# Causal attention with its scores recomputed with the keys on the partitions, and the scores for the row maximum still made of both key parts

## The chip, the cores and the metric

The kernel runs on one core of one Trainium2 chip. The metric is device time in microseconds (us), the median of several executions. PE is TensorE, DVE is VectorE, ACT is ScalarE, POOL is GpSimd.

## What is computed

Two batches of 2048 tokens with 256 features go through a half feed-forward block, causal attention with 16 query heads and 4 key/value heads of 64, and a second half feed-forward block. All arrays are fp32.

```python
x = x + 0.5 * ffn(layernorm(x), w_gate, w_up, w_down)     # silu(x wg) * (x wu), then wd; 768 hidden, int weights / 127
x = x + attn(layernorm(x), Wq, Wk, Wv, Wo)
x = x + 0.5 * ffn(layernorm(x), w_gate, w_up, w_down)

# attn, for each key/value head with its group of 4 query heads, after rotary embedding of q and k:
scores = einsum('bkgqd,bkpd->bkgqp', qg, k) * 64 ** -0.5
scores = where(causal, scores, -1e30)
probs = softmax(scores, axis=-1)
out = einsum('bkgqp,bkpd->bkgqd', probs, v)               # then out @ Wo
```

## The kernel before

One batch stays in SBUF (`res`). A batch runs feed-forward in 4 groups of 512 tokens, then attention in 4 passes (one per key/value head), then feed-forward again. A pass works on 16 query tiles of 128 tokens against the key tiles up to the diagonal, 136 blocks for each of the group's 4 heads. The passes are written as a plan: `AttentionPlan` (lines 80 to 253) gives each step of a pass a time, sorts the steps, and each engine walks the same list and issues its share of every step, waiting on semaphores whose counts come from the plan. There are three plans: `first` (projections ahead of the passes), `body` (run in a loop for passes 1 to 3 of a batch; its end projects the first tiles of the next head) and `last`.

The steps of a pass:

- PROJ (lines 977 to 991): q, k and v of one tile, into a score bank. DVE multiplies by the rotary tables (797, 799), POOL adds (527), ACT and POOL split the result into two fp32r parts (638, 639, 534, 537): the queries' parts lie above each other on the 128 contraction rows, and the keys stand in two matrices, each key part twice on the rows. Q and K (1000) turn them, so that the contraction lies on the partitions.
- S (1003 to 1018): scores of one head with the 128 queries on the partitions and up to 512 keys along the free dimension: two fp32r matmuls, one for each part of the keys, and a bf16 matmul that adds the causal mask on the diagonal block. Up to 4 chunks for a row of one head, 160 chunks a pass. Five PSUM banks (`score_bank`) go round.
- DVE takes the row maximum of each chunk (813, 816, 819), E (649 to 661) is ACT's exp with the negated maximum as its bias, and it accumulates the row sums.
- T (1019 to 1026): the probabilities have to have the keys on the partitions for the next product, so PE transposes each 128x128 block through two PSUM banks (`turn_bank`), and ACT or DVE copies it to SBUF (408).
- PV (1027 to 1045): the values of one key tile (128x64) are the weights, and the transposed probabilities of one head (128 columns) move. Two heads of a pair go to the two halves of the PSUM partitions.
- SUM, R, OT, Y: DVE makes the reciprocals of the row sums of 4 heads (834), POOL spreads them (553), PE turns them (1050), ACT copies (668), DVE multiplies the PV result by them (842), PE multiplies by the output weights (1058), DVE adds to `res` (854).

PE's queue is in order: a step whose wait is not met holds back all steps behind it. A matmul of plain fp32 is two instructions here (8704 for PV's 4352); fp32r and bf16 ones are one.

Of the kernel before, what the change touches and what calls it, by code (L numbers as in the profile page):

```python
# [17 lines left out]
F32 = mybir.dt.float32  # L18
F32R = mybir.dt.float32r
# [8 lines left out]
S_BANKS = 5  # L28
# [3 lines left out]
P_SLOTS = 9  # L32
STAGE_SLOTS = 4
ROW_SLOTS = 8
AHEAD = 4


EXP_LAG, TURN_LAG, VALUES_LAG, Y_LAG = (0.85, 1.6), (1.15, 1.6), (0.28, 1.2), (1.49, 1.17)
EXP_WORK, MAX_WORK = 0.19, 0.09
DVE_BIAS = 0.1  # L40


SCORES_SHARE, EXP_SHARE, SUM_AT, OT_LAG, PROJ_START = 1.0, 0.75, 1.05, 0.05, 0.5
RUN = 1

VALUES_ROWS, R_AT = 1.14, 0.65


PROJ_LAG = dict(PROJ=0.0, VAL=2.51, PART=2.99, Q=8, K=6.72)
NEXT_AT, NEXT_PAIR = 0.36, 1.8  # L50
LEAD = 1


class Counts:
# [3 lines left out]
    def __init__(self, engine, per_pass):  # L58
        self.engine = engine
        self.per_pass = per_pass  # L60
        self.before = {k: engine.alloc_register(f"before_{k}") for k in per_pass}
        self.value = [engine.alloc_register(f"count_{i}") for i in range(4)]
        self.n = 0

    def start(self, passes, counted=None):

        for k, n in self.per_pass.items():
            self.engine.reg_mul(self.before[k], passes, n)
            self.engine.reg_add(self.before[k], self.before[k], LEAD + (counted[k] if counted else 0))

# [9 lines left out]
class AttentionPlan:  # L80
# [3 lines left out]

    def __init__(self, which, tiles, heads, like=None):
        units = [(qt, pair) for qt in range(tiles) for pair in range(heads // 2)]
        self.units = units if which != "first" else []
        self.n_units = len(self.units)
        self.n_rows = 2 * self.n_units
        projected = {"first": range(AHEAD), "body": [*range(AHEAD, tiles), *range(AHEAD)], "last": range(AHEAD, tiles)}[which]
        self.tile_no = {t: i for i, t in enumerate(projected)}
        self.n_tiles = len(self.tile_no)

        start = [0.0]
        for g in range(self.n_rows):
            start.append(start[-1] + 0.84 + 0.22 * self.blocks(g // 2))

        def when(row):

            g = min(int(row), self.n_rows - 1)
            return start[g] + (row - g) * (start[g + 1] - start[g]) if self.n_rows else row

        timed = []  # L120
        for t in projected:

            at = when(heads * (t - AHEAD) + PROJ_START if t >= AHEAD else self.n_rows + NEXT_AT + NEXT_PAIR * (t // 2) + 0.3 * (t % 2))
            for kind, lag in PROJ_LAG.items():
                timed.append((at + lag, (kind, t)))
        for u in range(self.n_units):
            n = self.blocks(u)
            for g in (2 * u, 2 * u + 1):
                row = start[g + 1] - start[g]
                exp_at = start[g] + max(EXP_LAG[0] * row, EXP_LAG[1])  # L130
                turn_at = exp_at + max(TURN_LAG[0] * row, TURN_LAG[1])
                for c in range(self.chunks(g)):
                    part = row * (c + 0.5) / self.chunks(g)
                    timed += [(start[g] + SCORES_SHARE * part, ("S", g, c)), (exp_at + EXP_SHARE * part, ("E", g, c)), (turn_at + part, ("T", g, c))]
            values_at = turn_at + row + max(VALUES_LAG[0] * row, VALUES_LAG[1])
            timed += [(values_at + VALUES_ROWS * row * min((k // RUN + 0.5) * RUN / n, 1.0), ("PV", u, k)) for k in range(n)]
            qt, pair = self.units[u]
            if pair == heads // 2 - 1:

                ot_at = values_at + (VALUES_ROWS + OT_LAG) * row  # L140
                timed += [(exp_at + row * SUM_AT, ("SUM", qt)), (values_at + R_AT * row, ("R", qt)), (ot_at, ("OT", qt)),
                          (ot_at + max(Y_LAG[0] * row, Y_LAG[1]), ("Y", qt))]
        if which != "last":

            timed.append((max([at for at, s in timed if s[0] in ("OT", "VAL")]) + 0.01, ("MOVE",)))
        else:

            values_end = {s: at for at, s in timed}["PV", self.n_units - 2, tiles - 1]
            timed += [(start[-1] + 0.2, ("LN", 0)), (start[-1] + 1.0, ("LN", 1)), (values_end + 0.5, ("LN", 2))]
        timed.sort(key=lambda x: x[0])  # L150

        steps, held = [], []
        for _, s in timed:
            if s[0] == "PV":
                held.append(s)
                continue
            if s[0] in ("T", "OT", "MOVE"):
                steps += held
                held = []
            steps.append(s)  # L160
        self.steps = steps

        self.chunk_no = {s[1:]: i for i, s in enumerate(x for x in steps if x[0] == "S")}
        self.n_chunks = len(self.chunk_no)

        self.s_order = [("PROJ", s[1]) if s[0] == "PROJ" else s[1:] for s in steps if s[0] in ("PROJ", "S")]
        self.s_entry = {key: i for i, key in enumerate(self.s_order)}
        emptied = [("PROJ", s[1]) if s[0] == "VAL" else s[1:] for s in steps if s[0] in ("VAL", "E")]
        self.s_emptied = {key: i + 1 for i, key in enumerate(emptied)}
        self.n_s = len(self.s_order)  # L170

        self.t_entries = []

        work = {"E": ("act", EXP_WORK, 0.93e-3), "VAL": ("act", 0.2, 0), "PART": ("act", 0.7, 0), "Q": ("act", 0.5, 0), "R": ("act", 0.25, 0),
                "S": ("dve", MAX_WORK, 1.0e-3), "PROJ": ("dve", 0.9, 0), "K": ("dve", 0.33, 0), "OT": ("dve", 0.35, 0), "Y": ("dve", 0.35, 0),
                "SUM": ("dve", 0.3, 0)}
        done = {"act": -1e9, "dve": -1e9}
        for at, s in timed:
            w = self.width(*s[1:]) if s[0] in "EST" else 0
            if s[0] == "T":  # L180
                end = {"act": max(done["act"], at) + 0.07 + 0.8e-3 * w, "dve": max(done["dve"], at) + 0.07 + 1.0e-3 * w + DVE_BIAS}
                engine = like.t_engine[s] if like else min(end, key=end.get)
                self.t_entries.append((s, engine))
                done[engine] = end[engine]
            elif s[0] in work:
                engine, fixed, each = work[s[0] if s[0] != "K" or s[1] >= AHEAD else "Q"]
                done[engine] = max(done[engine], at) + fixed + each * w
            if s[0] in ("Q", "R") or (s[0] == "K" and s[1] < AHEAD):
                self.t_entries.append((s, "act"))
            elif s[0] in ("K", "Y"):  # L190
                self.t_entries.append((s, "dve"))
# [926 lines left out]
```

## Time and profile before

| | |
|---|---|
| median of 3 runs | 2608.16 us (2607.9 to 2608.38) |
| the profiled execution's span | 2604.8 us |
| PE busy | 2504.3 us, 96% |
| DVE busy | 1573.5 us, 60% |
| ACT busy | 1574.0 us, 60% |
| POOL busy | 486.8 us, 19% |
| attention, per batch | 1099.5 us (128.8 to 1228.3 in the first) |

The span is one execution, from its first to its last instruction; the median of the runs also has what lies around it, 3.4 us. Busy time counts an instruction from its start to its end; matmuls overlap in the array, so the time from start to start tells PE's pace better than the mean duration.

### The profile page before, as it was taken

What the parts mean: (1) busy time and instruction counts of PE and PEld (TensorE: products, weight loads), DVE (VectorE), ACT (ScalarE), POOL (GpSimd) and SP (SyncE); (2) the same over time, 40 slices, a digit from 0 to 9 for tenths busy, and PEclk for the clock granted to TensorE, in tenths of its full rate; (3) what the DMA queues carried; (4) which work ended last, traced back from release to release, by engine and by line L of the source; (5) the groups of instructions that cost most, each with busy time, mean ns of one, the idle gap of its engine ahead of it and who ended that gap; (6) DMA issues with size and microseconds to landing.
All of it is one profiled execution on the core that took longest, in us unless ns stands there. A gap on an engine that the chain in (4) does not pass through costs nothing.

```text
span 2604.8 us, 64141 instructions
## 1 busy us (share of the span) xinstructions
PE 2504.3 (96%) x19940; PEld 1868.6 (72%) x19940; DVE 1573.5 (60%) x3474; ACT 1574.0 (60%) x4307; POOL 486.8 (19%) x789
## 2 busy tenths in 40 slices
PE   6899999999999999999988999999999999999998
PEld 5767776777677777776866777767776777777767
DVE  4666655666466656665555666566665666566654
ACT  4466665666566656665434666656665666566653
POOL 4421003100311021100435210121003110211013
PEclk9999999999999999999999999999999999999999
DMA  4000000000000000000100000000000000000000
GB/s 126 1 2 2 2 2 3 2 2 2 2 2 2 2 2 2 2 2 2 49 18 1 2 2 2 2 3 2 2 2 3 2 2 2 2 2 2 2 1 33
DMA packets 11664, 18.70 MB, mean 7 GB/s; under 512 B 448, under 2 KB 10176, under 8 KB 11328
## 3 DMA queue, kind: packets, MB, share of 16 engines
q1 hardware_dynamic: 8448, 8.39, 1.0%
q0 software_dynamic: 1040, 3.67, 0.5%
q8 instruction: 186, 3.05, 0.5%
q10 hardware_dynamic: 1840, 2.36, 0.3%
q14 instruction: 150, 1.23, 0.2%
HBM read 10.22 MB, written 4.19 MB: 6 GB/s over the span
## 4 chain that ended last, share of the span: by engine, by line
PE 81%; issue 11%; POOL 5%; ACT 1%; DVE 1%; POOLq 0%; DVEq 0%; ACTq 0%
PE bank L1025 23%; PE bank L1042 22%; PE bank L1013 20%; PE bank L989 6%; PE bank L1058 4%; POOL split L509 4%; PE bank L1000 2%; PE bank L1017 1%; PE bank L1050 1%; ACT probs L658 1%; ACT probsT L408 1%; PE bank L927 0%; PE bank L945 0%; POOL rstd L503 0%; POOL stage L534 0%
## 5 line engine op out<-in xcount | busy, mean ns | idle before, releaser
L658 ACT ACTIVATE probs<-bank,neg_max 128x512 f32<-128x512 f32 (+3 forms) x1280 | 798.2, 631 | 340.2 <-DVE neg_max L819 276.4
L816 DVE TENSOR_REDUCE chunk_max<-bank 128x1 f32<-128x512 f32 (+2 forms) x1152 | 712.8, 621 | 416.8 <-PE bank L1013 234.7
L1013 PE MATMUL bank<-split 128*128 128x384 f32 (+2 forms) x2560 | 835.1, 410 | 0.0
L1025 PE MATMUL bank<-ident,probs 128*128 128x128 f32 x4352 | 735.0, 285 | 3.8 <-ACT probsT L408 2.1
L1042 PE MATMUL bank<-probsT,values 128*64 128x128 f32 x8704 | 673.0, 283 | 0.3
L408 ACT COPY probsT<-bank 128x512 f32<-128x512 f32 (+3 forms) x808 | 418.2, 519 | 374.3 <-PE bank L1025 365.7
L1042 PEld LDWEIGHTS bank<-probsT,values 128*64 128x64 f32 x8704 | 456.7, 136 | 214.2 <-issue 186.5
L1025 PEld LDWEIGHTS bank<-ident,probs 128*128 128x128 f32 x4352 | 467.9, 141 | 175.8 <-issue 121.8
L1013 PEld LDWEIGHTS bank<-split 128*128 128x128 f32 x2560 | 397.8, 193 | 26.9 <-ACT probs L658 5.2
L408 DVE COPY probsT<-bank 128x512 f32<-128x512 f32 (+3 forms) x472 | 290.6, 616 | 166.1 <-PE bank L1025 163.9
L527 POOL TENSOR_TENSOR rotated<-rope_a,rope_b 128x320 f32<-128x320 f32 x128 | 110.8, 865 | 829.9 <-DVE rope_b L799 829.9
L658 ACT ACTIVATION_READ_ACCUMULATOR probs<-bank,neg_max 128x1 f32 x1280 | 263.4, 206 | 0.0
L989 PE MATMUL bank<-wqkv,lnT 128*128 (+1 forms) x512 | 194.9, 507 | 17.9 <-issue 14.7
L553 POOL COPY recip_wide<-recip 128x256 f32<-128x256 f32 x128 | 51.0, 399 | 794.0 <-DVE recip L834 699.9
L509 POOL TENSOR_TENSOR split<-probsT,split 128x512 fp32r<-128x512 f32 x96 | 123.6, 1301 | 195.7 <-ACT split L612 195.7
L797 DVE TENSOR_TENSOR rope_a<-bank,cos_t 128x320 f32<-128x320 f32 x128 | 63.0, 492 | 144.6 <-PE bank L989 132.4
L1058 PE MATMUL bank<-wout,attnT 128*128 (+1 forms) x512 | 133.9, 384 | 8.0 <-ACT probsT L408 6.6
L534 POOL TENSOR_TENSOR stage<-rotated,stage 128x256 fp32r<-128x256 f32 x128 | 93.6, 731 | 219.5 <-ACT stage L639 219.5
L989 PEld LDWEIGHTS bank<-wqkv,lnT 128*128 128x128 f32 x512 | 91.9, 195 | 59.4 <-issue 23.9
L1000 PE MATMUL bank<-ident_r,stage 128*128 128x128 f32 x768 | 113.4, 260 | 6.7 <-POOL stage L537 3.0
L1017 PE MATMUL bank<-causal,ident_b 128*128 128x128 bf16 x512 | 118.8, 232 | 0.0
L927 PE MATMUL bank<-split,upT 128*128 128x512 f32 x384 | 107.6, 403 | 9.5 <-DVE probsT L739 9.5
(70 smaller groups left out, 1963.9 us busy)
## 6 DMA issues: line engine op xcount, KB each, us to landing
res<-in_L_attn_hidden_states SPq DMA_DIRECT2D x8, 512.0 KB, 3.8
out<-res SPq DMA_DIRECT2D x8, 512.0 KB, 3.0
wqkv<-in_L_attn_Wq POOLq DMA_DIRECT2D x2, 512.0 KB, 9.3
wout<-in_L_attn_Wo POOLq DMA_DIRECT2D x1, 1024.0 KB, 13.7
probsT<-in_L_ffn_w_gate ACTq DMA_DIRECT2D x1, 768.0 KB, 5.1
probsT<-in_L_ffn_w_up ACTq DMA_DIRECT2D x1, 768.0 KB, 12.4
probsT<-in_L_ffn_w_down ACTq DMA_DIRECT2D x1, 768.0 KB, 17.6
cos_t<-rope_cos POOLq DMA_DIRECT2D x1, 512.0 KB, 15.5
```

Of the source, the lines that this page charges most:

```text
L408: return copy(pT[:, k:k + w // P, :], turn_bank[plan.t_index[s] % 2][:, 0:w].rearrange("p (k t) -> p k t", t=P))
L509: nc.gpsimd.tensor_tensor(h_lo[:, m, :], h32[:, m % 2, :], h_hi[:, m, :].bitcast(F32), ALU.subtract).then_inc(h_lo_ready, 1)
L527: nc.gpsimd.tensor_tensor(rotated[:, t % STAGE_SLOTS, :], rope_a[:, :], rope_b[:, :], ALU.add).then_inc(rot_ready, 1)
L658: nc.scalar.activation(probs[:, i % P_SLOTS, 0:w], score_bank[plan.s_entry[g, c] % S_BANKS][:, 0:w], ACT.Exp, bias=neg_max[:, g % ROW_SLOT ...
L816: nc.vector.tensor_reduce(chunk_max[:, slot, c:c + 1], src, AX_X, ALU.max).then_inc(max_done, 1)
L989: last = nc.tensor.matmul(pb[:, 0:QKV], lnT[:, c, t * P:(t + 1) * P], wqkv[:, bass.ds((head * DC + c) * QKV, QKV)], start=(c == 0), stop=( ...
L1000: last = nc.tensor.transpose(tb[:, a * P:(a + 1) * P].bitcast(F32R), stage[:, t % STAGE_SLOTS, first + a, :], ident_r[:, :])
L1013: last = nc.tensor.matmul(sbk[:, 0:n], queries[:, head, qt * P:(qt + 1) * P], keys[:, part, k0:k0 + n], start=(part == 0), stop=(part == 1 ...
L1017: last = nc.tensor.matmul(sbk[:, w - P:w], ident_b[:, :], causal[:, :], start=False, stop=True)
L1025: last = nc.tensor.transpose(tb[:, a * P:(a + 1) * P], probs[:, i % P_SLOTS, a * P:(a + 1) * P], ident[:, :])
L1042: last = nc.tensor.matmul(attn_bank[hh * DH:(hh + 1) * DH, pair * P:(pair + 1) * P], values[:, k, :], pT[:, plan.prob_block(u, hh) + k, :] ...
L1058: last = nc.tensor.matmul(tb[:, 0:D], attnT[:, qt % 2, pair * P:(pair + 1) * P], wout[:, bass.ds((kv * PAIRS + pair) * D, D)], start=(pair ...
```

## The change

The probabilities are no longer transposed. For each block the scores are made a second time, with the 128 keys on the partitions and the 128 queries of all 4 heads along 512 columns, and the exp of that is what PV needs.

- S stays as it was (both parts of the keys, causal mask, maximum on DVE), but only the maximum of it is used. S for the first three query tiles of a head is made at the end of the pass before, or in the `first` plan.
- D: DVE makes, for each query tile, 4 diagonal matrices with the negated maxima.
- ST: for each block, in one PSUM bank: a matrix of ones times these diagonals (which spreads the negated maximum over all key rows), then the two key parts times the queries; on the diagonal block a bf16 matmul adds a mask of 512 columns. ACT's exp of the bank goes straight to `probsT`, 17 slots.
- ACC: POOL adds up the exps of the blocks of a query tile, one 128x512 addition per block from the second on, each waiting for the one before.
- PV: values of one key tile as weights, 256 columns (two heads) moving, twice per block. Two PSUM banks for two query tiles.
- SUM: PE multiplies a matrix of ones by the accumulated exps, so that the row sums lie spread over the rows as the PV result does; DVE makes their reciprocal (128x256, out of PSUM) and multiplies.
- R, OT, T, the copies of T, POOL's spreading and ACT's row sums go. ACT takes all copies of Q and K and the moving of the values, DVE none.
- One ring of six PSUM banks serves PROJ, Q, K, S, ST and Y in the order of the plan.
- The plan works in groups of 4 blocks: ST of the group with the other steps between them, then PV of the group before. SUM of a query tile is due two groups after that of its last block, and in any case ahead of the first PV of the tile after the next. 6 tiles instead of 4 are projected ahead of a pass.
- The output weights are loaded by 4 DMAs instead of 1, with the heads in another order. The normalised input of the feed-forward block has a tensor of its own.

The core of the diff:

```diff
-S_BANKS = 5
+RING = 6
...
-P_SLOTS = 9
+P_SLOTS = 17
...
+GROUP = 4
+AHEAD = 6
+S_AHEAD = 3
...
+            for u in range(S_AHEAD, tiles):
+                a = self.start[u] - u - 4
+                scores(u, max(a, 0), max(a + u, 2.5))
+            for u in range(tiles):
+                g = (self.start[u + 1] - 1) // GROUP
+                timed.append((GROUP * (g + 2) + 3.9, ("SUM", u)) if u < tiles - 1 else (end + 3.9, ("SUM", u)))
+                if u < tiles - 1:
+                    timed.append((GROUP * (g + 3) + 1.5, ("Y", u)))
...
+            for g in range(groups + 1):
+                top = GROUP * (g + 1) if g < groups else 1e9
+                mine = [s for at, s in timed if GROUP * g <= at < top and s[0] != "SUM"]
+                sums = [s for at, s in timed if GROUP * g <= at < top and s[0] == "SUM"]
+                n = min(GROUP, end - GROUP * g)
+                for i in range(n):
+                    self.steps.append(("ST", GROUP * g + i))
+                    if GROUP * g + i >= 2:
+                        self.steps.append(("ACC", GROUP * g + i - 2))
+                    self.steps += mine[len(mine) * i // n:len(mine) * (i + 1) // n]
+                if n <= 0:
+                    self.steps += [("ACC", i) for i in range(end - 2, end)]
+                    self.steps += mine
+                if g >= 1:
+                    for i in range(GROUP * (g - 1), min(GROUP * g, end)):
+                        u, j = self.blocks[i]
+                        if j == 0 and u >= 2 and ("SUM", u - 2) not in self.steps:
+                            self.steps.append(("SUM", u - 2))
+                        self.steps.append(("PV", i))
+                        if which == "body" and i == self.start[tiles - 1] + AHEAD - 1:
+                            self.steps.append(("MOVE",))
+                self.steps += [s for s in sums if s not in self.steps]
...
+        self.ring = [s for s in self.steps if s[0] in ("PROJ", "S", "Q", "K", "ST", "Y")]
+        self.ring_no = {s: i for i, s in enumerate(self.ring)}
...
+        work = sb("work", [P, (P_SLOTS + 2) * CHUNK], F32)
+        probsT = work[:, 0:P_SLOTS * CHUNK].rearrange("p (k t) -> p k t", t=CHUNK)
+        row_acc = work[:, P_SLOTS * CHUNK:(P_SLOTS + 2) * CHUNK].rearrange("p (k t) -> p k t", t=CHUNK)
...
+        ring_bank = bank[0:RING]
+        turn_bank = attn_bank = bank[6:8]
...
+                    elif s[0] == "ACC":
...
+                        pool.wait_ge(exp_done, count("block", i + 1))
+                        if j == 1:
+                            pool.wait_ge(sum_ready, count("unit", u - 1))
+                        else:
+                            pool.wait_ge(added, count("acc", plan.acc_no[i]))
+                        other = probsT[:, (i - 1) % P_SLOTS, :] if j == 1 else row_acc[:, u % 2, :]
+                        nc.gpsimd.tensor_tensor(row_acc[:, u % 2, :], probsT[:, i % P_SLOTS, :], other, ALU.add).then_inc(added, 1)
...
+                    elif s[0] == "ST":
...
+                        act.wait_ge(added, count("acc", plan.adds_until(i - P_SLOTS)) if i != P_SLOTS else count("acc", 0))
+                        if i == P_SLOTS:
+                            act.wait_ge(sum_ready, count("unit", 1))
+                        nc.scalar.activation(probsT[:, i % P_SLOTS, :], ring_bank[plan.bank(s)][:, :], ACT.Exp).then_inc(exp_done, 1)
...
+                        old = plan.start[(u - DIAG_SLOTS) % TILES + 1] - 1
+                        dve.wait_ge(ring_ready, count("ring", plan.ring_no["ST", old] + 1 if plan.blocks and u != S_AHEAD else 0))
+                        nc.vector.tensor_tensor(diag[:, slot, :, :], ident[:, :].unsqueeze(1).broadcast_to([P, G, P]),
+                                                neg_max[:, slot, :].unsqueeze(2).broadcast_to([P, G, P]), ALU.mult).then_inc(diag_ready, 1)
...
+                        dve.wait_ge(sum_ready, count("unit", u + 1))
+                        dve.wait_ge(attn_ready, count("unit", u))
+                        nc.vector.reciprocal(recipT[:, :], attn_bank[u % 2][:, PAIRS * P:2 * PAIRS * P]).then_inc(recip_done, 1)
+                        dve.wait_ge(recip_done, count("unit", u + 1))
+                        dve.wait_ge(pv_done, count("block", plan.start[u + 1]))
+                        dve.wait_ge(ring_ready, count("ring", plan.ring_no["Y", u - 2] + 1 if u >= 2 else 0))
+                        nc.vector.tensor_tensor(attnT[:, u % 2, :], attn_bank[u % 2][:, 0:PAIRS * P], recipT[:, :],
                                                 ALU.mult).then_inc(attn_ready, 1)
...
+                    elif s[0] == "ST":
+                        i = s[1]
+                        u, j = plan.blocks[i]
+                        if j == 0:
+                            pe.wait_ge(diag_ready, count("diag", plan.diag_no[u] + 1 if u >= S_AHEAD else u + 1 - S_AHEAD))
+                        sb_ = take_ring_bank(s)[:, :]
+                        nc.tensor.matmul(sb_, ones_r[:, :], diag[:, u % DIAG_SLOTS, :, :], start=True, stop=False)
+                        for part in range(2):
+                            last = nc.tensor.matmul(sb_, keys[:, part, j * P:(j + 1) * P], queries[:, :, u * P:(u + 1) * P],
+                                                    start=False, stop=(part == 1 and j < u))
+                        if j == u:
+                            last = nc.tensor.matmul(sb_, ident_b[:, :], causal_kq[:, :, :], start=False, stop=True)
+                        last.then_inc(ring_ready, 1)
                     elif s[0] == "PV":
 
+                        i = s[1]
+                        u, j = plan.blocks[i]
+                        if i == 0:
+                            pe.wait_ge(values_moved, count("moved", 0))
+                        if j == 0:
+                            pe.wait_ge(attn_ready, count("unit", u - 1))
+                        pe.wait_ge(exp_done, count("block", i + 1))
+                        for half in range(2):
+                            last = nc.tensor.matmul(attn_bank[u % 2][half * DH:(half + 1) * DH, 0:PAIRS * P],
+                                                    values[:, j, :], probsT[:, i % P_SLOTS, half * PAIRS * P:(half + 1) * PAIRS * P],
+                                                    start=(j == 0), stop=(j == u))
+                        last.then_inc(pv_done, 1)
+                    elif s[0] == "SUM":
+                        u = s[1]
+                        if u >= 1:
+                            pe.wait_ge(added, count("acc", plan.acc_no[plan.start[u + 1] - 1] + 1))
+                        sums = row_acc[:, u % 2, :] if u >= 1 else probsT[:, 0, :]
+                        for half in range(2):
+                            last = nc.tensor.matmul(attn_bank[u % 2][half * DH:(half + 1) * DH, PAIRS * P:2 * PAIRS * P], ones[:, 0:DH],
+                                                    sums[:, half * PAIRS * P:(half + 1) * PAIRS * P], start=True, stop=True)
+                        last.then_inc(sum_ready, 1)
```

## Rows read from the trace of the kernel before

**Rows 1.** Page: span; busy time, share, instructions; granted clock in 40 slices.

```profile
span 2604.8 us, 64141 instructions
...
PE 2504.3 (96%) x19940; PEld 1868.6 (72%) x19940; DVE 1573.5 (60%) x3474; ACT 1574.0 (60%) x4307; POOL 486.8 (19%) x789
...
PEclk9999999999999999999999999999999999999999
```

**Rows 2.** Page: the chain that ended last, by engine.

```profile
PE 81%; issue 11%; POOL 5%; ACT 1%; DVE 1%; POOLq 0%; DVEq 0%; ACTq 0%
```

**Rows 3.** Table by stretches: us, then busy PE, PEld, DVE, ACT, POOL, clock.

```profile
128.80:407.50 278.70, 272.93 (x2274) 199.30 (x2273) 169.54 (x375) 177.48 (x506) 41.02 (x81) 1.00 0.01 2
686.40:960.80 274.40, 272.44 (x2275) 199.73 (x2273) 169.69 (x375) 176.20 (x505) 41.00 (x81) 0.99 0.01 2
960.80:1228.30 267.50, 263.41 (x2230) 193.06 (x2228) 168.66 (x379) 170.15 (x485) 33.21 (x65) 1.00 0.01 2
```

**Rows 4.** Groups by shape: count, busy us, mean ns, idle before, releasers.

```profile
L1025 PE MATMUL bank<-ident,probs 128*128 128x128 f32 x4352 | 735.0, 285 | 3.8 <-ACT probsT L408 2.1 <-ACT probs L658 1.0
L1042 PE MATMUL bank<-probsT,values 128*64 128x128 f32 x8704 | 673.0, 283 | 0.3
L1025 PEld LDWEIGHTS bank<-ident,probs 128*128 128x128 f32 x4352 | 467.9, 141 | 175.8 <-issue 121.8 <-ACT probsT L408 14.0 <-DVE res L854 8.4
```

**Rows 5.** Timeline of PE: start, length (us), merged instructions of one kind.

```profile
134.82 0.44 PE L1042 MATMUL bank<-probsT,values 128*64 128x128 f32 x4
...
395.76 2.51 PE L1042 MATMUL bank<-probsT,values 128*64 128x128 f32 x41
...
1002.10 0.66 PE L1042 MATMUL bank<-probsT,values 128*64 128x128 f32 x8
1002.69 0.55 PE L1025 MATMUL bank<-ident,probs 128*128 128x128 f32 x3
1002.99 0.59 PE L1013 MATMUL bank<-split 128*128 128x384 f32 x2
1003.51 0.66 PE L1042 MATMUL bank<-probsT,values 128*64 128x128 f32 x8
1004.10 0.44 PE L1025 MATMUL bank<-ident,probs 128*128 128x128 f32 x2
...
1014.88 0.88 PE L1042 MATMUL bank<-probsT,values 128*64 128x128 f32 x12
```

**Rows 6.** Timeline of PE in a feed-forward group.

```profile
34.05 1.09 PE L927 MATMUL bank<-split,upT 128*128 128x512 f32 x4
34.97 1.09 PE L927 MATMUL bank<-split,gateT 128*128 128x512 f32 x4
```

**Rows 7.** Waits: who waited for whom, us, times, longest.

```profile
PEld bank L1042 <- issue: 186.5, 618, 0.5
```

**Rows 8.** Timeline at the end of the first pass and after the loop's return.

```profile
397.78 1.70 PE L1042 MATMUL bank<-probsT,values 128*64 128x128 f32 x28
...
399.70 0.42 DVE L842 TENSOR_TENSOR attnT<-bank,recipT 128x256 f32<-128x256 f32 x1 [3.28 <-PE bank L1042]
...
405.69 2.62 PE L989 MATMUL bank<-wqkv,lnT 128*128 x4 [3.42 <-issue]
```

**Rows 9.** Groups by shape on POOL and DVE.

```profile
L509 POOL TENSOR_TENSOR split<-probsT,split 128x512 fp32r<-128x512 f32 x96 | 123.6, 1301 | 195.7 <-ACT split L612 195.7
...
L834 DVE RECIPROCAL recip<-row_sum 128x4 f32<-128x4 f32 x128 | 22.8, 178 | 14.9
...
L819 DVE TENSOR_REDUCE neg_max<-chunk_max 128x1 f32<-128x4 f32 x128 | 20.1, 157 | 4.4
```

**Rows 10.** Timeline of POOL: the first statistics of the execution.

```profile
23.34 1.05 POOL L503 TENSOR_TENSOR rstd<-var_eps,minus_half 128x4 f32<-128x4 f32 x1 [11.20 <-DVE var_eps L716]
```

**Rows 11.** Table by stretches: the first us after the loop's return.

```profile
405.60:408.40 2.80, 2.71 (x6) 1.59 (x6) 0.05 (x1) 0.14 (x1) 0.00 (x0) 0.58 0.04 9
```

## What the change will do to the time

> **What bounds the kernel now.** I read the page first: TensorE (PE) is busy for 2504.3 of 2604.8 us at nearly full granted clock, and the chain that ended last lies on PE for 81% and on "issue" for 11% [rows 1, 2]. So what PE has to issue, and where it has to stand, is the time. The table by stretches gives the unit of the argument: a pass is one key/value head of one batch, there are eight, and a body pass takes 278.7 us, of which PE is busy 272.9, ScalarE 177.5, VectorE 169.5 and GpSimd 41.0 [rows 3]. A last pass takes 267.5; the pass before it, which has no loop return either, 274.4; the last projects four tiles fewer, so a tile's projection and turning is 6.9 / 4 = 1.7 us. A busy PE says little of its pace, so I went to the groups by shape for the counts [rows 4] and to the timeline for the distances. Three transposes last 0.55 us and two 0.44, so one is 0.11; twelve value matmuls last 0.88 and eight 0.66, so one is 0.055 [rows 5]; four fp32r matmuls of 512 columns start 0.92 after the four before them, so one is 0.23, each with a weight load of its own that is thereby hidden [rows 6].
>
> The timeline has one more thing: from one burst of value matmuls to the next stands 1.41 us, and its work is 8 x 0.055 + 3 x 0.11 + 2 x 0.23 x 384/512 = 1.11 [rows 5]. The missing 0.30 is the way into and out of the 64-column form. The waits agree: weight loads of the value matmuls stood 186.5 us in 618 places, 0.30 each, with nothing to wait for [rows 7]. A body pass has 112 such bursts; the first and the last of one pass stand in rows 5.
>
> **The change, part by part, per body pass.** A pass has 136 blocks (query tile u with a key tile j up to u) of four heads.
> - Scores for the maximum (S): the same 160 chunks, two key parts and the causal matmul. Nothing changes on PE, and VectorE's reductions are the same.
> - Added, ST: three fp32r matmuls of 512 columns for each block (minus the maximum through a matrix of ones, then both key parts), 136 x 3 x 0.23 = 93.8 us, and a 512-column causal matmul on 16 diagonal blocks, 16 x 0.23 = 3.7 [rows 6]. Their weights load as those of the FFN do.
> - Removed, T and R: 544 transposes (4352 over eight passes [rows 4]) and two for each of 16 query tiles, at 0.11: 63.3 us. Their copies on ScalarE and VectorE, the accumulator reads and GpSimd's spreading go too; these engines are at two thirds and less, so that is worth only the waits that PE had for them: the transposes' weight loads stood 14.0 us for ScalarE's copies and 8.4 for VectorE, (14.0 + 8.4) / 8 = 2.8 us a pass [rows 4].
> - PV: half as many matmuls, of 256 columns for 128. Transposes at 128 and fp32r matmuls at 512 columns are paced by columns, so I take 0.11 each and no change: 544 x 0.11 = 1088 x 0.055 = 59.8.
> - Added, SUM: the row sums, ones by the accumulated rows, four instructions of the PV form per query tile: 16 x 4 x 0.11 = 7.0.
> - Bursts: PV now comes after every fourth ST, 34 bursts for 112: 78 x 0.30 = 23.4 less.
>
> Sum on PE: 93.8 + 3.7 + 7.0 - 63.3 - 23.4 = +17.8, less the 2.8 of waits.
>
> The new waits. Row sums are made on GpSimd, 120 adds of 512 columns in a chain per pass. The nearest row, a 512-column subtraction there, takes 1.30 [rows 9]; with the wait for the add before it I take 1.36. 120 x 1.36 and the rotary work of 16 tiles (most of the 41.0 us a pass [rows 3], some 36) are 199 us of some 300. Four blocks' adds and a tile's rotary work are 4 x 1.36 + 2.2 = 7.6, where PE has 7 to 10 with S in it; only near the end, without S, does PE come down to 4 x 0.69 + 16 x 0.11 + 0.30 = 4.8. The sum over a query tile is due eight blocks later, so I cost the adds at nothing; if that cover goes, PE waits in SUM and everything behind stands, since its queue is in order. In the last pass the last group is 7.1 us of PE ahead of SUM (4 x 0.69 + 0.23 + 32 x 0.11 + two bursts' 0.60) against six adds, 8.2: about 1.5 us lost once a batch, with the first exp.
>
> After SUM VectorE inverts 128x256 sums out of PSUM and multiplies, and only then may that PSUM bank be used again. For query tiles 0 to 3 the plan puts SUM right or one block ahead of the first PV of tile u + 2, which waits for the bank, and at the pass's end Y of tile 15 follows SUM at once: five places where PE stands for the whole chain, with the next ST queued behind. The chain: end of a matmul after its last column 0.17 (mean 0.283 less 0.11 [rows 4]); to VectorE 0.22 (the burst from 397.78 ends at 399.48, VectorE starts at 399.70 [rows 8]); the reciprocal; some 0.05 to the next step; the multiplication 0.42 [rows 8]; back to PE 0.1, like 0.05 an estimate between nothing and the 0.22. The reciprocal was only seen at 4 columns: 178 ns, where a reduction of 4 took 157 [rows 9]. If the 21 ns are a fixed delay, 256 columns take 0.42 as the multiplication does; if they are paid by the element, 256 x 5.25 ns + 0.157 = 1.5. I take 1.5, since this is the only row of the operation; from a base of 150 ns it would be 1.9, the upper end. A stop is then 2.46, taken as 2.5, and five are 12.5 us. Later SUMs hide behind six ring banks, about 3 us of PE (an S chunk 0.35 to 0.46, an ST 0.69).
>
> VectorE's new diag product (16 a pass) is issued four blocks ahead of its use; ScalarE's 136 exps of 512 columns replace 160 exps with their reads, so it is further from PE than before.
>
> Body pass: 17.8 - 2.8 + 12.5 = +27.5. Last pass: the same, + 1.5, less what moves ahead of the passes (two tiles x 1.7 and twelve S chunks x 0.3 = 7.0): +22.0. Stage ahead of the passes: +8, the moved work and three diag products. FFN and start-up: GpSimd has more to set up, but stands 11.2 us until the first statistics [rows 10]; nothing, and a few us if that cover were gone. A batch: 3 x 27.5 + 22.0 + 8 = 112.5. The execution: 2604.8 + 225 = 2829.8; the median of the runs lies 3.4 above the span: **2833**.
>
> On the reciprocal, the Trainium skill, page "VectorE: DVE Perf Modes", section on the 8-slice pipeline, says that it is an iterated division with a repeat count of 8. By that an estimate is 8 x 256 / 0.96 GHz + 0.15 = 2.3 us, and the sum would be 2833 + 40 x 0.8 = 2865. That a 4-column reciprocal costs more than a 4-column reduction fits it; no row has a wide one.
>
> **Rivals.**
> - *Short reciprocal*, 0.42: each of 40 stops is 1.08 shorter, 2833 - 43 = 2790. For it: the 21 ns may be a fixed delay. Against: a reduction of as many columns on the same engine has none. 22%.
> - *Longer stops.* After the loop's return PE had stood 3.4 us; four projections then took 2.62 us at a granted clock of 0.58 [rows 8, 11], between the levels of 1.2 and 2.4 GHz, half of it lost. If the clock falls in stops of 2.5 us as well, each adds 1.3: 2833 + 40 x 1.3 = 2885. A VectorE backlog behind mid-pass reciprocals, up to 1 us for each of 11 tiles, adds up to 88 in its place: 2921. 20%.
> - *A lost pace.* PV's 0.055 means that both 64-column halves run at once (a transpose of as many columns takes 0.11). If 256-column ones don't, PV doubles: + 8 x 59.8 = 478, 3311. Or GpSimd's adds take 2.2 us, (305 - 36) / 120, and more, from which it is the bound. 5%.
> - *Faster: PV paced by its weight loads.* Each of the 8704 has one, of 64 columns [rows 4]. If these take the 0.055 and not columns, halving the instructions halves PV: - 8 x 29.9, 2833 - 239 = 2594; with the short reciprocal 2551. It decides where a 256-column instruction starts 0.06 or less after the one before. Against: 0.11 and 0.23 at 128 and 512 columns follow columns. 5%.
>
> **How the numbers follow.** The forecast has 48%. A measurement of this kernel can tell about 0.2% (5 us) from no change. Low end: short reciprocal (-43), and the 34 bursts cost nothing beside ST's form, whose way in and out no row shows (- 8 x 34 x 0.30 = 82): 2708, taken as 2705. High end: the clock's 2885 with part of the backlog, 2935. Outside lie the lost pace and the faster rival, 10%, and the tails. Faster: the last rival, 0.04; within 0.2%: that rival half true, 0.02; slower 0.94.
>
> **What would show it.** Right: about 306 us a body pass with PE busy over 90%; ST's matmuls 0.23 apart; PV at 0.11 per instruction in 34 bursts a pass; a reciprocal group of 128 instructions near 1.5 us; PE waiting for VectorE's multiplication at five places a pass, 2.5 us each; GpSimd's adds near 1.3 us and PE's SUM hardly waiting for them. Wrong: a pass under 285 or over 320 us, GpSimd busy without gaps, long waits of ST for ring banks, or PE's granted clock below 0.95 in the passes.

## The result, and the profile after

The changed kernel takes 2901.74 us (median of 4 runs, 2899.91 to 2904.88) where the kernel before takes 2608.27: a ratio of 1.1129 [1.1113, 1.1145], slower by 293 us. The profiled execution spans 2903.1 us against 2604.8 [rows 1], 298.3 more. The forecast was 2833, in a range of 2705 to 2935.

The page of the kernel after, its first part and the chain by engine:

```profile
span 2903.1 us, 51715 instructions
...
PE 2711.5 (93%) x14884; PEld 1942.3 (67%) x14884; DVE 1535.9 (53%) x2618; ACT 1000.9 (34%) x2003; POOL 1683.1 (58%) x1620
...
PE 82%; issue 9%; POOL 4%; DVE 4%; DVEq 0%; POOLq 0%; ACT 0%; ACTq 0%
```

PE issues a quarter fewer matmuls than before and is busy for 207 us longer; ScalarE is relieved of 573 us, which buys nothing, since it was not the bound. VectorE appears in the chain with 4%, where it had 1% [rows 2].

The mean granted clock of the two profiled executions, from the view of the cores, before and after:

```profile
core 0: 2604.8 us, clock 0.989
```

```profile
core 0: 2903.1 us, clock 0.969
```

What the clock withheld is (1 - 0.989) x 2604.8 = 28.7 us before and 0.031 x 2903.1 = 90.0 us after (each to about 1.4, by the last digit of the clock): 61 us more. This counts every stretch at the lower level, also those in which PE stood and lost nothing by it.

The table by stretches, the first and third body pass and the last pass of the first batch after (us, then busy PE, PEld, DVE, ACT, POOL, clock), against [rows 3]:

```profile
135.00:451.40 316.40, 299.59 (x1641) 209.13 (x1641) 164.62 (x269) 105.85 (x218) 190.16 (x184) 0.97 0.01 1
...
765.00:1077.10 312.10, 298.23 (x1640) 208.28 (x1641) 164.05 (x268) 105.79 (x218) 190.17 (x184) 0.98 0.00 1
1077.10:1376.60 299.50, 284.90 (x1544) 198.03 (x1544) 158.09 (x253) 96.01 (x186) 177.99 (x161) 0.97 0.00 1
```

The first body pass grew by 37.7 us where 27.5 were forecast. PE is busy 26.7 longer in it; at a clock of 0.97 against 1.00 some 9.5 of that are lost pace (to about 2, by the last digit), which leaves 17.2 of work, and 17.8 were forecast. PE idles 16.8 us for 5.8, 11.0 more. The first batch's passes end at 1376.6 for 1228.3, 148.3 later, where 112.5 were forecast.

The groups of the kernel after that carry the change (count | busy us, mean ns | idle before):

```profile
L493 POOL TENSOR_TENSOR work<-work 128x512 f32<-128x512 f32 x960 | 1245.4, 1298 | 442.5 <-PE bank L975 259.6
...
L949 PE MATMUL bank<-split 128*128 128x512 f32 x2176 | 693.1, 400 | 0.0
L964 PE MATMUL bank<-work,values 128*64 128x256 f32 x4352 | 539.6, 388 | 84.1 <-DVE attnT L771 84.1
...
L947 PE MATMUL bank<-diag,ones_r 128*128 128x512 f32 x1088 | 516.6, 475 | 17.7 <-issue 12.6
...
L767 DVE RECIPROCAL recipT<-bank 128x256 f32<-128x256 f32 x128 | 225.0, 1758 | 184.3 <-PE bank L975 183.6
```

L493 is the add for the row sums, L947 and L949 are ST, L964 is PV, L767 the reciprocal of the row sums; in the timelines L935 is S and L938 its causal mask. The reciprocal took 1758 ns; 1.5 us had been taken.

The timeline of PE after, a burst of value matmuls and two ST behind it (start, length, merged instructions):

```profile
303.71 0.23 PE L938 MATMUL bank<-causal,ident_b 128*128 128x128 bf16 x1
303.87 1.95 PE L964 MATMUL bank<-work,values 128*64 128x256 f32 x16
305.75 0.50 PE L947 MATMUL bank<-diag,ones_r 128*128 128x512 f32 x1
306.08 0.62 PE L949 MATMUL bank<-split 128*128 128x512 f32 x2
306.55 0.97 PE L935 MATMUL bank<-split 128*128 128x512 f32 x4
307.36 0.39 PE L947 MATMUL bank<-diag,ones_r 128*128 128x512 f32 x1
307.59 0.63 PE L949 MATMUL bank<-split 128*128 128x512 f32 x2
308.05 0.86 PE L935 MATMUL bank<-split 128*128 128x384 f32 x4
```

Sixteen PV instructions take 305.75 - 303.87 = 1.88 with the way out of their form, so 0.11 each. The second ST is 308.05 - 307.36 = 0.69, three times 0.23; the one behind the burst is 306.55 - 305.75 = 0.80.

The waits of the kernel after (us in all, times, longest):

```profile
PE bank L964 <- DVE attnT L771: 84.1, 32, 2.7
...
PE bank L983 <- DVE attnT L771: 20.7, 8, 2.6
...
PE bank L975 <- POOL work L493: 2.8, 2, 1.4
```

32 waits of PV and 8 of Y (L983) for VectorE's multiplication: four and one in each of eight passes, 104.8 us of idle. SUM (L975) waits for GpSimd twice, 1.4 us each, once a batch. One such stop from the timeline of all engines:

```profile
166.36 0.60 PE L975 MATMUL bank<-work,ones 128*64 128x256 f32 x4
...
167.10 1.76 DVE L767 RECIPROCAL recipT<-bank 128x256 f32<-128x256 f32 x1 [0.55 <-PE bank L975]
...
169.05 0.42 DVE L771 TENSOR_TENSOR attnT<-bank,recipT 128x256 f32<-128x256 f32 x1 [0.19 <-DVE recipT L767]
...
169.60 0.69 PE L964 MATMUL bank<-work,values 128*64 128x256 f32 x2 [2.64 <-DVE attnT L771]
```

SUM's last column is in at 166.36 + 4 x 0.11 = 166.80, the next PV starts at 169.60: 2.80 us. The table by stretches around this stop and the one before it, whose PV starts at 157.54:

```profile
157.50:159.10 1.60, 1.56 (x8) 1.04 (x9) 0.00 (x0) 0.00 (x0) 0.18 (x1) 1.00 0.00 0
159.10:162.50 3.40, 3.40 (x11) 2.38 (x11) 1.12 (x2) 0.69 (x2) 0.00 (x0) 0.50 0.00 0
166.00:169.40 3.40, 0.96 (x10) 0.36 (x6) 2.66 (x4) 0.00 (x0) 2.34 (x4) 0.99 0.00 0
169.40:172.80 3.40, 3.20 (x11) 1.88 (x12) 0.07 (x1) 0.00 (x0) 2.65 (x3) 0.51 0.02 5
```

Behind both stops PE works for 3.4 us at the lower level of the clock (0.50 and 0.51), though it had been at the full one up to them; about 1.7 us go with each. Not every stop has such a fall. Of the second pass, a stop without one and a stop with one, 5 us from the end of each:

```profile
474.50:479.50 5.00, 4.99 (x26) 3.64 (x27) 1.76 (x4) 2.10 (x5) 0.15 (x1) 1.00 0.00 0
499.30:504.30 5.00, 5.00 (x19) 3.51 (x20) 1.50 (x3) 1.15 (x4) 3.82 (x5) 0.66 0.00 0
```

The trace's record of the granted clock, gone through from end to end, has 36 stretches at the lower level, of 3.4 to 10.2 us, 179 us in all; the kernel before has 11, 61 us in all. Of the changed kernel's 36, 22 stand at 32 stops of PV, 3.4 us each, beginning between 0.4 us ahead of the stop's end and 1.6 us behind it; at the other 10 stops, equally long, there is none. So 22 x 1.7 = 37 us of the loss belong to these stops. Most of the rest of the growth lies around the ends of the passes, where 58 us stand at the lower level and 24 did before.

### The profile page after: what moved, and what is told of

It reads as the page before. It is cut to its first block, busy times and chain, and to the rows that moved or that the text cites. A ratio compares the mean times of both kernels' runs of the same rounds, so it can differ in the third digit from the quotient of the medians.

```text
span 2903.1 us, 51715 instructions
## 1 busy us (share of the span) xinstructions
PE 2711.5 (93%) x14884; PEld 1942.3 (67%) x14884; DVE 1535.9 (53%) x2618; ACT 1000.9 (34%) x2003; POOL 1683.1 (58%) x1620
## 4 chain that ended last, share of the span: by engine, by line
PE 82%; issue 9%; POOL 4%; DVE 4%; DVEq 0%; POOLq 0%; ACT 0%; ACTq 0%
PE bank L935 18%; PE bank L964 17%; PE bank L949 17%; PE bank L947 11%; PE bank L909 6%; PE bank L983 4%; POOL split L451 3%; DVE recipT L767 2%; PE bank L920 2%; PE bank L975 2%; PE bank L938 1%; PE bank L952 1%; PE bank L868 1%; DVE attnT L771 1%; PE bank L850 0%
## 5 line engine op out<-in xcount | busy, mean ns | idle before, releaser
L493 POOL TENSOR_TENSOR work<-work 128x512 f32<-128x512 f32 x960 | 1245.4, 1298 | 442.5 <-PE bank L975 259.6
L602 ACT ACTIVATE work<-bank 128x512 f32<-128x512 f32 x1088 | 651.9, 599 | 1359.9 <-PE bank L949 1016.1
L748 DVE TENSOR_REDUCE chunk_max<-bank 128x1 f32<-128x512 f32 (+2 forms) x1152 | 684.0, 620 | 548.2 <-PE bank L935 406.1
L935 PE MATMUL bank<-split 128*128 128x384 f32 (+2 forms) x2560 | 719.7, 384 | 0.0
L949 PE MATMUL bank<-split 128*128 128x512 f32 x2176 | 693.1, 400 | 0.0
L964 PE MATMUL bank<-work,values 128*64 128x256 f32 x4352 | 539.6, 388 | 84.1 <-DVE attnT L771 84.1
L935 PEld LDWEIGHTS bank<-split 128*128 128x128 f32 x2560 | 476.7, 192 | 100.1 <-issue 5.6
L947 PE MATMUL bank<-diag,ones_r 128*128 128x512 f32 x1088 | 516.6, 475 | 17.7 <-issue 12.6
L964 PEld LDWEIGHTS bank<-work,values 128*64 128x64 f32 x4352 | 286.9, 137 | 264.6 <-issue 128.1
L949 PEld LDWEIGHTS bank<-split 128*128 128x128 f32 x2176 | 417.7, 192 | 69.0
L767 DVE RECIPROCAL recipT<-bank 128x256 f32<-128x256 f32 x128 | 225.0, 1758 | 184.3 <-PE bank L975 183.6
L947 PEld LDWEIGHTS bank<-diag,ones_r 128*128 128x128 f32 x1088 | 210.9, 194 | 141.3 <-issue 118.6
L983 PE MATMUL bank<-wout,attnT 128*128 (+1 forms) x512 | 140.4, 398 | 21.3 <-DVE attnT L771 20.7
L760 DVE TENSOR_TENSOR diag<-ident,neg_max 128x512 fp32r<-128x512 f32 x128 | 124.8, 975 | 14.2
L983 PEld LDWEIGHTS bank<-wout,attnT 128*128 128x128 f32 x512 | 94.0, 194 | 47.7 <-DVE attnT L771 34.3
L938 PE MATMUL bank<-causal,ident_b 128*128 128x128 bf16 x512 | 119.1, 233 | 0.0
```

What stands on the lines that cost most here:

```text
L493: nc.gpsimd.tensor_tensor(row_acc[:, u % 2, :], probsT[:, i % P_SLOTS, :], other, ALU.add).then_inc(added, 1)
L602: nc.scalar.activation(probsT[:, i % P_SLOTS, :], ring_bank[plan.bank(s)][:, :], ACT.Exp).then_inc(exp_done, 1)
L748: nc.vector.tensor_reduce(chunk_max[:, u % 2, h, c:c + 1], src, AX_X, ALU.max).then_inc(ring_emptied["dve"], 1)
L767: nc.vector.reciprocal(recipT[:, :], attn_bank[u % 2][:, PAIRS * P:2 * PAIRS * P]).then_inc(recip_done, 1)
L935: last = nc.tensor.matmul(mb[:, 0:n], queries[:, h, u * P:(u + 1) * P], keys[:, part, k0:k0 + n], start=(part == 0), stop=(part == 1 and n ...
L938: last = nc.tensor.matmul(mb[:, w - P:w], ident_b[:, :], causal[:, :], start=False, stop=True)
```

## The experiments

The theory after the result: the work on PE is as forecast; what the forecast lacked is that the stops are longer than taken, and the clock behind them. The rivals: GpSimd's chain of adds holds PE up; the added matmuls cost more than their columns. Each run below is compared by its profiled span with the 2903.1 of the changed kernel, in three terms from its own rows: PE's idle in the stops (104.8), the clock withheld (90.0), and waits that are new.

**E1, a shorter operation in the stop.**

```diff
-nc.vector.reciprocal(recipT[:, :], attn_bank[u % 2][:, PAIRS * P:2 * PAIRS * P]).then_inc(recip_done, 1)
+nc.vector.tensor_copy(recipT[:, :], attn_bank[u % 2][:, PAIRS * P:2 * PAIRS * P]).then_inc(recip_done, 1)
```

> The reciprocal of the row sums (128x256, out of PSUM) is replaced by a copy of the same shape, so the output is not normalised; nothing else changes. The reciprocal took 1.76 us in the changed kernel, a copy of 256 columns out of PSUM took 0.42. Stops theory (PE stands for the VectorE chain at five places a pass, and the granted clock falls behind some of the stops): each of 40 stops loses 1.34 us, 54 us, and with shorter stops the clock should fall less often (35 half-clock stretches against 11 before, 118 us more, which cost up to half of that), so another 20 to 40 us: 2810 to 2850. Stream theory (the extra time lies in PE's own instructions, above all ST's weight loads): no change beyond 10 us, about 2895. GpSimd theory (the chain of adds is what PE waits for): no change.

2809.35 us, 1.0773 [1.0755, 1.0791] of before. The copy of the same shape took 425 ns, 1.33 us less. Its waits:

```profile
PE bank L964 <- DVE attnT L771: 41.4, 32, 1.3
...
PE bank L983 <- DVE attnT L771: 10.0, 8, 1.2
```

At a clock of 0.984 in 2807.7 us: idle 51.4 for 104.8 gives 53.4; the clock withholds 44.9 for 90.0, which gives 45.1. Together 98.5, and the span fell by 95.4. So nearly half of what a shorter stop gives comes by way of the clock: three quarters of the additional clock loss vanish though not one stop fewer is made. Where they vanish is seen in the stretch from some 5 us after the start of a pass to shortly ahead of its end, with its four stops of PV: two such stretches of the changed kernel, then the same two of this run (the clock is the number behind the five engines).

```profile
140.00:445.00 305.00, 293.46 (x1624) 205.51 (x1622) 161.50 (x265) 103.97 (x216) 190.16 (x184) 0.98 0.00 1
1079.00:1370.00 291.00, 280.33 (x1533) 195.47 (x1531) 155.91 (x251) 96.01 (x186) 176.72 (x160) 0.97 0.00 1
```

```profile
140.00:430.00 290.00, 284.55 (x1597) 201.56 (x1611) 140.80 (x263) 103.94 (x216) 189.34 (x184) 1.00 0.00 1
1043.00:1320.00 277.00, 271.41 (x1517) 191.39 (x1529) 137.41 (x251) 95.72 (x186) 176.76 (x160) 1.00 0.00 1
```

It is 1.00 in all eight passes of this run: none of the 32 stops of 1.2 to 1.3 us has a fall behind it, where 22 of the 32 stops of 2.6 us have one. What E1 still loses to the clock lies at the starts and ends of the passes and outside them.

**E2, fewer stops.** SUM is due a group of four blocks earlier, so three of the four PV that waited for its bank now come well behind it.

```diff
-timed.append((GROUP * (g + 2) + 3.9, ("SUM", u)) if u < tiles - 1 else (end + 3.9, ("SUM", u)))
+timed.append((GROUP * (g + 1) + 3.9, ("SUM", u)) if u < tiles - 1 else (end + 3.9, ("SUM", u)))
```

> SUM of a query tile is due one group of four blocks after its last block instead of two, so that VectorE's chain runs while PE does the next four ST; the work is the same. Only the places of tile 0 and the end of a pass keep PE standing directly. Stops theory: three of five stops a pass go, 24 x 2.9 = 70 us, and with them most of the half-clock stretches, 20 to 40 us: 2790 to 2835. Without an effect of the clock 2830. Stream theory: no change, 2900. GpSimd theory: the adds are due earlier, so PE waits longer in SUM, slower than 2902.

2818.31 us, 1.0811 [1.0793, 1.0829]. PE's waits of this run:

```profile
PE bank L983 <- DVE attnT L771: 20.7, 8, 2.6
PE bank L964 <- DVE attnT L771: 20.4, 8, 2.6
PE bank L947 <- ACT values L567: 12.5, 8, 1.6
```

At a clock of 0.977 in 2813.7 us, 24 of 40 stops are gone at the full length of those that stay: idle 63.7 less, clock 64.7 for 90.0, 25.3 less, and a new wait of 12.5 (early in each pass an ST now waits for a bank that ScalarE empties): 76.5 in all. The span fell by 89.4; the tails of 24 SUM, 0.16 each, are 4 of the other 13, and the rest I could not place. With E1, whose stops stay and shorten, this shows that the stops cost at least what was read, and that the clock goes with them, though not in proportion: 24 of 40 stops go, and 25 of the 61 us. Of the eight stops of PV that are left, four have a fall behind them.

**E3, the second pass of the scores for the maximum left out.**

```diff
-for part in range(2):
-    last = nc.tensor.matmul(..., keys[:, part, k0:k0 + n], start=(part == 0), stop=(part == 1 and not last_chunk))
+last = nc.tensor.matmul(..., keys[:, 0, k0:k0 + n], start=True, stop=not last_chunk)
```

> S is made of the first key part alone, one matmul for two; the shift of the softmax is then only close to the maximum, and the result stays the same up to rounding. A pass loses 160 matmuls of 256 to 512 columns, 31 us by 0.23 per 512 columns. If PE's stream sets the time throughout: 8 x 31 = 250 us less, about 2650. If VectorE's reductions (136 us a pass) or GpSimd's adds (162 us a pass) become what ends last in the stretches rich in S, less than that: 2700 or more. The stops should stay as they are.

2685.04 us, 1.0296 [1.0265, 1.0328]: 217 less than the changed kernel. The waits of this run (its line numbers are one lower from there on):

```profile
PE bank L963 <- DVE attnT L771: 84.1, 32, 2.7
PE bank L982 <- DVE attnT L771: 32.7, 48, 2.6
PE bank L974 <- POOL work L493: 12.8, 8, 1.7
```

The span is 2678.7 us at a clock of 0.965. The 250 us of matmuls are the estimate put down ahead of the run; by the pages of the two kernels PE is busy for 2459.4 us where it was for 2711.5, some 252 less. Y's waits grow by 12.0, SUM's for GpSimd by 10.0, and the clock withholds 93.8 for 90.0. 250 - 12.0 - 10.0 - 3.8 = 224.2, and the span fell by 224.4. The matmuls that went cost their columns; with less for PE to do, GpSimd's adds begin to be awaited, and Y waits for VectorE's chain at 48 places for 8. VectorE's reductions had room: they are 684.0 us over eight passes in the changed kernel, 85 a pass and not the 136 taken above.

**E4, short adds.**

```diff
+w = CHUNK if j == 1 else DH
-nc.gpsimd.tensor_tensor(row_acc[:, u % 2, :], probsT[:, i % P_SLOTS, :], other, ALU.add).then_inc(added, 1)
+nc.gpsimd.tensor_tensor(row_acc[:, u % 2, 0:w], probsT[:, i % P_SLOTS, 0:w], other[:, 0:w], ALU.add).then_inc(added, 1)
```

> GpSimd's adds from the third block of a tile on are 64 columns wide instead of 512, so the row sums of the other columns miss blocks; the chain, its waits and the order stay. GpSimd's work falls from 190 to about 80 us a pass. Stops theory and stream theory: only PE's waits for the adds go (2.8 + 5.4 us in the trace), ScalarE's waits for them (50 us) had cover: 2890 to 2902. GpSimd theory: 50 us and more less.

2899.22 us, 1.111 [1.1088, 1.1131]. The adds by group (120 of 512 columns and 840 of 64 in one line) and PE's wait of this run (its line numbers are one higher):

```profile
L494 POOL TENSOR_TENSOR work<-work 128x64 f32<-128x64 f32 (+1 forms) x960 | 427.1, 445 | 877.9 <-ACT work L603 571.4 <-PE bank L976 278.7 <-POOL work L494 0.3
```

```profile
PE bank L965 <- DVE attnT L772: 84.1, 32, 2.7
```

The adds take 818 us less of GpSimd, and the time is the changed kernel's; the stops are the same to the tenth. GpSimd does not hold PE up in the changed kernel, beyond the 2.8 us above.

**E5, E1 and E2 together.**

> Both of the first two edits together: SUM a group earlier, and a copy in place of the reciprocal (the output is not normalised). Two short stops a pass remain (1.56 us each). Stops theory: from the early SUM's 2818, 16 stops are 1.3 us shorter, 21 us, and of the 130 us at half clock some 60 go, worth up to 30: 2770 to 2800. What is then left above the kernel before is PE's stream: 8 x 15 = 120 us by the sum of the prediction, 16 to 25 of the stage ahead and the last stops, about 2770; a stream dearer than that by ST's weight loads shows as 2790 or more.

2783.76 us, 1.0675 [1.0657, 1.0692]. PE's waits of this run:

```profile
PE bank L947 <- ACT values L567: 12.4, 8, 1.6
...
PE bank L983 <- DVE attnT L771: 10.0, 8, 1.2
PE bank L964 <- DVE attnT L771: 9.8, 8, 1.2
```

At a clock of 0.985 in 2783.0 us: idle 85.0 less, clock 41.7 for 90.0, 48.3 less, the new wait 12.4 more, 120.9 in all; the span fell by 120.1. What is left above the kernel before is 176 us; 19.8 of it are the sixteen short stops, 13 the clock, 12.4 the new wait, and the rest, some 130, is what the forecast put at 125 for PE's work and the stage ahead.

**E6, E2 with the remaining stops filled.** The reciprocal is back. SUM of tile 0 stands right behind the first PV, and the work for the next pass (last turning, scores of its third tile) behind the last SUM, ahead of Y.

```diff
-turn = end - 11.5 + t if t < STAGE_SLOTS else end - 2 + t - STAGE_SLOTS
+turn = end - 11.5 + t if t < STAGE_SLOTS else end - 2 + 2.05 * (t - STAGE_SLOTS)
...
-scores(u, end - 7 + 2.6 * u, end - 4.6 + 2.6 * u)
+scores(u, end - 7 + 2.6 * u, end - 4.6 + 2.6 * u) if u < 2 else scores(u, end + 0.1, end + 0.9)
...
 if n <= 0:
     self.steps += [("ACC", i) for i in range(end - 2, end)]
-    self.steps += mine
...
 self.steps.append(("PV", i))
+if i == 0:
+    self.steps.append(("SUM", 0))
...
 self.steps += [s for s in sums if s not in self.steps]
+if n <= 0:
+    self.steps += mine
```

> On top of the early SUM: SUM of tile 0 right behind the first block's PV, and at a pass's end Q and K of the sixth tile and S of the third tile of the next head moved between SUM and Y of tile 15. All the work is the kernel's own. Stops theory: the remaining two stops a pass shrink by about 0.9 and 1.6 us, 8 x 0.9 + 6 x 1.6 = 17 us, and the half-clock stretches by up to 30 us: 2770 to 2800. Stream theory: 2815.

2797.59 us, 1.0731 [1.0713, 1.0749], 104 less than the changed kernel. PE's waits of this run (its line numbers are three higher):

```profile
PE bank L978 <- POOL work L496: 17.8, 8, 2.4
PE bank L967 <- DVE attnT L774: 13.5, 8, 1.7
PE bank L950 <- ACT values L570: 12.4, 8, 1.6
...
PE bank L986 <- DVE attnT L774: 5.2, 2, 2.6
```

At a clock of 0.985 in 2795.2 us: idle in the stops 18.7 for 104.8, clock 41.9 for 90.0, the waits for GpSimd 15.0 more and for ScalarE 12.4 more: 106.8; the span fell by 107.9. Y stands only once a batch. What hides the stop at a pass's end uncovers GpSimd's last adds: of the 20.4 + 20.7 - 18.7 = 22.4 us of idle that it saves over E2, some two thirds come back there. With the clock, 41.9 for 64.7, it should still gain some 30 over E2; it gains 18.5, so the surplus of E2 is not there in E6, and where it went is open.

**E7 and E8, the design without the second pass and without the stops:** E2 with E3, and E6 with E3.

> The early SUM and the maximum of one key part together. If the two gains (83 and 217 us) add up: about 2602, the time of the kernel before. If with less of S between the blocks GpSimd's adds are due too soon (162 us a pass, now against some 270 of PE), PE waits in SUM and less is gained: 2620 to 2650.

> The three edits together: early SUM with tile 0 first, the end of a pass filled, and the maximum of one key part. If all gains add: 2602 less 20 to 45 us, 2555 to 2585, faster than the kernel before by 1 to 2%. If GpSimd's adds or VectorE's chain limit by then: 2600 or more.

E7: 2586.01 us, 0.9921 [0.9905, 0.9938] of before. E8: 2568.12 us, 0.984 [0.9824, 0.9857], a shorter time than either kernel's: 1.6% below the one before, small but clear of the noise, and 334 us below the changed one. The longest waits of PE in E8:

```profile
PE bank L977 <- POOL work L496: 27.5, 14, 3.3
PE bank L966 <- DVE attnT L774: 13.5, 8, 1.7
PE bank L949 <- ACT values L570: 12.5, 8, 1.6
```

Here GpSimd's adds are the longest wait, 27.5 us. By the same terms E7 should have gained 304 and E8 325; they gained 319 and 334 in the span. The surplus of 9 to 15 us, like the 13 of E2, stays open.

## Why the forecast went as it did

The direction came out by the working forecast: PE was the bound and stayed it, the transposes and the bursts that go are less than the ST stream that comes, and VectorE's chain adds five stops a pass. The time missed by 69 us, and two terms make it up.

| us of the span | forecast | measured |
|---|---|---|
| work on PE, waits removed, stage ahead, moves | 125 | 298.3 - 111 - 61 = 126 |
| 40 stops | 40 x 2.5 = 100 | 104.8 + 40 x 0.16 = 111 |
| clock | 0 | 61 |
| sum | 225 | 298.3 |

The 0.16 is the tail of SUM, 166.80 to 166.96, which the row counts as busy. The first row's measured value is what remains, so it is not a measurement of its parts, and the 126 flatters the 125. Laid over the times in which PE was busy, the lower clock took about 74 us after and 22 before, 52 more and not 61; by that the first row is about 135. That the streams cost what was said is read from the burst above (0.69, 0.11) and from E3, whose sum rests on the same 0.23 a matmul as the 93.8 for ST; that it closes to 0.2 us is partly chance, as E2's leaves 13.

- *Work on PE, right as a sum.* 17.2 us of busy time more in the first body pass by the rows, for 17.8. PV's instructions came at 0.11, so neither the lost pace nor the faster PV (0.06 or less) occurred. The terms met the sum partly by luck. I added up the distances from start to start over both traces (idle time left out, the lower clock counted half; the wait for a step's weights falls to the step before it). Per pass ST takes 106 us for 97.5 and SUM 8.9 for 7.0, the transposes that went were 61 for 63.3, and all other steps together, those outside the passes too, take 34 less for 23.4. S is among those, 99 us less in the execution: with the same matmuls as before it was said not to change on PE.
- *GpSimd, right.* The adds took 1298 ns, SUM waited at one place a batch, 1.4 us for a forecast 1.5, and E4 shows that the rest is covered.
- *The stop, mis-sized.* The forecast's chain was 0.17 + 0.22 + 1.5 + 0.05 + 0.42 + 0.1; the stop at 166.80 was 0.16 + 0.14 + 1.76 + 0.19 + 0.42 + 0.13 = 2.80. The reciprocal is most of the difference: 1.5 was worked out by the element from a row of four, and 1758 ns are (1.758 - 0.157) / 256 = 6.3 ns a column instead of 5.25. The number and the places of the stops, four PV and one Y in every pass, were as forecast.
- *On the reciprocal,* the Trainium skill, page "VectorE: DVE Perf Modes", section on the 8-slice pipeline, states a repeat count of 8, and the estimate worked out from it was 2.3 us. The trace has 1.76, between that and the 1.5: by the 178 ns of 4 columns and the 1758 of 256 the operation is paid by the element, at several times the price of a copy (425 ns here), but not at the 8.3 ns that eight steps at the 0.96 GHz of the estimate would be.
- *The clock, the step that failed.* The forecast had the granted clock unchanged in its sum, and put its fall behind stops of 2.5 us into the rival "longer stops", at 1.3 us each and 20%. The runs showed that fall: 61 us, which is 1.5 a stop over the 40. That the rival's 1.3 comes near is partly luck: it had every stop lose it, where 22 of 32 stops of PV lost 1.7, and most of the rest came at the ends of the passes. The row that the rival rested on, a clock of 0.58 behind 3.4 us of standing [rows 8, 11], was a row of the trace; that the forecast's own sum assumed five stops a pass nearly as long, without their effect, was the inconsistency. With 61 it would have said 2894. Of the rival's other part, a backlog on VectorE, nothing showed; so the measured time lies inside the range because an effect that did not occur had lifted its upper end from the rival's 2885 to 2935.
- *The short reciprocal* as a rival had the wrong price too. It counted the idle time alone, 43 us for 1.08 a stop; by that the 1.33 taken from each stop in E1 would be worth 53. It was worth 92, since the clock came back with it.

Two things were not tried by a run of their own: the price of a burst's way in and out (34 a pass; the rows above show some 0.11 in and 0.12 out and 0.11 on the ST behind it, about the 0.30 taken), and what decides whether the clock falls: 2.6 us of standing had a fall behind it at 22 of 32 places and 1.3 us at none of 32, and nothing here tells the 22 from the other 10.

## What to carry to other kernels

When PE is the bound, price a step that hands work from another engine to PE by columns, and compare streams first: here the second pass for the maximum alone is 217 of the 293 us, and a maximum that only has to keep the exponent in range does not need both key parts. Then look for each place where the order of steps puts a result right ahead of the PE instruction that needs its buffer: moved four blocks earlier and with work behind it, the same instructions took 104 us less (E6). Count such a stop twice, once for its idle time and once for what the granted clock shows behind a standing of that length in the same trace. Here shortening the 40 stops gave back more of the clock (45 us, E1) than taking 24 of them out (25 us, E2).

## What was not expected of the hardware

- PE's clock fell from 2.4 to 1.2 GHz (1.00 to 0.50) for 3.4 us behind stops in which PE had stood for 2.6 us and worked at the full level before; in one case 1.6 us of work at the full level lay between. Of 32 such stops inside the passes 22 had the fall, of 32 that stood 1.2 to 1.3 us (E1) none; with these the clock withheld 45 us in all, for 90 with the long ones and 29 before.
- A reciprocal of 128x256 numbers out of PSUM takes 1758 ns, a copy of the same 425 ns and a reciprocal of 128x4 178 ns [rows 9].
- VectorE's product of identity and maximum, 128x512 with fp32r out, took 975 ns in the mean (128 of them, 124.8 us), but 727 in the median, from 681 to 1802; it was nobody's wait here.
